# Differential attention: one projection with a shuffled rotary half, other banks, and the normalisation on ScalarE

## The diff under test

Queries and keys are projected once (three blocks of 128 rows where there were six), into bank 0; the value projection goes first, into bank 3, and has a semaphore of its own. The product with the sines is swapped by halves across partitions with a shuffle on VectorE between the first maxima and the first shift. The copies of the values on ScalarE come at the end of the turn before. The normalisation of xn moves to ScalarE (scale and offset per row) from turn 1 on. Both reciprocals are one instruction, and lambda goes into the last subtraction. The causal mask is added by two matmuls of 64 rows each instead of 128. The waits follow the new banks.

```diff
-        w_qk = sb("w_qk", [P, KC, 6 * P])
+        w_qk = sb("w_qk", [P, KC, 3 * P])
# ScalarE
-                if valid(t + 2):
-                    act.wait_ge(projected, t + 3)
-                    for b in range(2):
-                        for half in range(2):
-                            done = nc.scalar.copy(kept[64 * half:64 * half + 64, t + 2, b, :], ps[64 * b:64 * b + 64, 4, 3 * P:4 * P])
-                    done.then_inc(v_kept, 1)
...
                     take_probsT(0)
+                    if valid(t + 3) and started(t, 1):
+                        act.wait_ge(xT_psum, t + 3)
+                        nc.scalar.activation(xn[:], core.x[:, t + 3, :], ACT.Identity, bias=ln_offset[:, bass.ts(t + 3, 1)],
+                                             scale=ln.rstd[:, bass.ts(t + 3, 1)]).then_inc(xn_ready, 1)
                     take_probsT(1)
...
                     exponentials(1)
+                if valid(t + 3):
+                    act.wait_ge(v_projected, t + 4)
+                    for b in range(2):
+                        for half in range(2):
+                            done = nc.scalar.copy(kept[64 * half:64 * half + 64, t + 3, b, :], ps[64 * b:64 * b + 64, 3, 2 * P:3 * P])
+                    done.then_inc(v_kept, 1)
# VectorE
+SWAP_HALVES = [lane ^ (D_HD // 2) for lane in range(32)]
-                if valid(t + 3):
+                if valid(t + 3) and not started(t, 1):
...
-                    (ln if started(t, 1) else lead_ln).normalise(xn[:], t + 3).then_inc(xn_ready, 1)
+                    lead_ln.normalise(xn[:], t + 3).then_inc(xn_ready, 1)
...
                     dve.wait_ge(projected, t + 3)
-                    nc.vector.tensor_tensor(rot_b[:], ps[:, 5, 0:3 * P], rotary[:, 1], ALU.mult)
-                    dve.wait_ge(v_kept, t + 3)
-                    nc.vector.tensor_tensor(rot_a[:], ps[:, 4, 0:3 * P], rotary[:, 0], ALU.mult).then_inc(rot_parts, 1)
+                    nc.vector.tensor_tensor(rot_b[:], ps[:, 0, 0:3 * P], rotary[:, 1], ALU.mult).then_inc(rot_products, 1)
+                    nc.vector.tensor_tensor(rot_a[:], ps[:, 0, 0:3 * P], rotary[:, 0], ALU.mult).then_inc(rot_parts, 1)
+                    dve.wait_ge(rot_products, t + 3)
                 if valid(t + 1):
                     maxima(0)
                     bound(0)
+                if valid(t + 2):
+                    nc.vector.stream_shuffle(rot_c[:], rot_b[:], SWAP_HALVES).then_inc(rot_swaps, 1)
+                if valid(t + 1):
                     shift(0)
...
-                    nc.vector.tensor_tensor(rot[:], rot_a[:], rot_b[:], ALU.add).then_inc(rot_ready, 1)
+                    dve.wait_ge(rot_swaps, t + 3)
+                    nc.vector.tensor_tensor(rot[:], rot_a[:], rot_c[:], ALU.add).then_inc(rot_ready, 1)
...
-                    for r in range(2):
-                        nc.vector.reciprocal(pair(inv[:, r]), sums[r]).then_inc(inv_ready, 1)
-                    dve.wait_ge(inv_ready, 2 * t + 2)
+                    nc.vector.reciprocal(inv[:].rearrange("p r (g h) -> p r g h", h=2), sums).then_inc(inv_ready, 1)
+                    dve.wait_ge(inv_ready, t + 1)
...
-                    nc.vector.tensor_scalar(inv[:, 1], inv[:, 1], lam[:], None, ALU.mult).then_inc(inv_lam, 1)
...
-                    nc.vector.tensor_tensor(attn[:], part0[:], part1[:], ALU.subtract).then_inc(attn_ready, 1)
+                    nc.vector.scalar_tensor_tensor(attn[:], part1[:], minus_lam[:], part0[:], ALU.mult, ALU.add).then_inc(attn_ready, 1)
# TensorE
-                    for bank in banks:
-                        nc.tensor.matmul(ps[:, bank, :], ident_bf[:], causal[:], start=True, stop=False, skip_group_check=True)
+                    for half, bank in enumerate(banks):
+                        rows = slice(64 * half, 64 * half + 64)
+                        nc.tensor.matmul(ps[:, bank, :], causal_rows[rows], causal[rows], start=True, stop=False, skip_group_check=True)
...
                     pe.wait_ge(keys_ready, t + 2)
+                    if valid(t + 2):
+                        pe.wait_ge(v_kept, t + 3)
...
-                    if valid(t + 2):
-                        pe.wait_ge(rot_parts, t + 3)
                     score(1)
                 if valid(t):
                     turn_probs(1)
                     pe.wait_ge(values_ready, t + 1)
+                    if valid(t + 2):
+                        pe.wait_ge(rot_parts, t + 3)
...
                     pe.wait_ge(xT_ready, t + 4)
-                    if valid(t + 1):
-                        pe.wait_ge(shifted[1], t + 2)
-                    elif valid(t + 2):
-                        pe.wait_ge(rot_parts, t + 3)
...
-                    for m in range(6):
+                    for c in range(KC):
+                        done = nc.tensor.matmul(ps[:, 3, 2 * P:3 * P], xT[:, c * P:(c + 1) * P], w_v[:, c],
+                                                start=(c == 0), stop=(c == KC - 1))
+                    done.then_inc(v_projected, 1)
+                    if valid(t + 2):
+                        pe.wait_ge(rot_parts, t + 3)
+                    for m in range(3):
                         for c in range(KC):
-                            nc.tensor.matmul(ps[:, 4 + m // 3, (m % 3) * P:(m % 3 + 1) * P], w_qk[:, c, m * P:(m + 1) * P],
+                            done = nc.tensor.matmul(ps[:, 0, m * P:(m + 1) * P], w_qk[:, c, m * P:(m + 1) * P],
                                              xT[:, c * P:(c + 1) * P], start=(c == 0), stop=(c == KC - 1))
-                    for c in range(KC):
-                        done = nc.tensor.matmul(ps[:, 4, 3 * P:4 * P], xT[:, c * P:(c + 1) * P], w_v[:, c],
-                                                start=(c == 0), stop=(c == KC - 1))
                     done.then_inc(projected, 1)
```

More of the change, by code:

```diff
@@ L229, in differential_attention @@
         causal = sb("causal", [P, 8 * SEQ], BF16)
-        ident_bf = sb("ident_bf", [P, P], BF16)
+        causal_rows = sb("causal_rows", [P, P], BF16)
         lam_in = sb("lam_in", [P, 4, D_HD])
-        lam_prod, lam_dot, lam_exp, lam = sb("lam_prod", [P, 2, D_HD]), sb("lam_dot", [P, 2]), sb("lam_exp", [P, 2]), sb("lam", [P, 1])
+        lam_prod, lam_dot, lam_exp, lam, minus_lam = sb("lam_prod", [P, 2, D_HD]), sb("lam_dot", [P, 2]), sb("lam_exp", [P, 2]), sb("lam", [P, 1]), sb("minus_lam", [P, 1])
         rms_eps = sb("rms_eps", [P, 1])
+        ln_offset = sb("ln_offset", [P, TILES])
         xn, xT = sb("xn", [P, E]), sb("xT", [P, E])
-        rot_a, rot_b, rot = sb("rot_a", [P, 3 * P]), sb("rot_b", [P, 3 * P]), sb("rot", [P, 3 * P])
+        rot_a, rot_b, rot_c, rot = sb("rot_a", [P, 3 * P]), sb("rot_b", [P, 3 * P]), sb("rot_c", [P, 3 * P]), sb("rot", [P, 3 * P])
         keys = sb("keys", [P, D_HEADS // 2, P])
@@ L255, in differential_attention @@
             sem(n) for n in ("consts_set", "lam_ready", "lam_dots", "lam_exps", "wo_scaled", "lam_steps"))
-        xn_ready, xT_psum, xT_ready, projected, v_kept, rot_parts, rot_ready, values_ready, keys_ready = (
-            sem(n) for n in ("xn_ready", "xT_psum", "xT_ready", "projected", "v_kept", "rot_parts", "rot_ready", "values_ready", "keys_ready"))
+        xn_ready, xT_psum, xT_ready, v_projected, projected, v_kept, rot_parts, rot_ready, values_ready, keys_ready = (
+            sem(n) for n in ("xn_ready", "xT_psum", "xT_ready", "v_projected", "projected", "v_kept", "rot_parts", "rot_ready", "values_ready", "keys_ready"))
         scored, top_raw, top_ready, shifted, exp_done, probsT_psum, probsT_ready = (
             core.sems("da_" + n, 2) for n in ("scored", "top_raw", "top_ready", "shifted", "exp_done", "probsT_psum", "probsT_ready"))
-        heads_psum, headsT_ready, heads_rows, inv_ready, inv_lam, parts_ready, attn_ready, squares_ready, square_sums = (
-            sem(n) for n in ("heads_psum", "headsT_ready", "heads_rows", "inv_ready", "inv_lam", "parts_ready", "attn_ready", "squares_ready", "square_sums"))
+        heads_psum, headsT_ready, heads_rows, inv_ready, parts_ready, attn_ready, squares_ready, square_sums = (
+            sem(n) for n in ("heads_psum", "headsT_ready", "heads_rows", "inv_ready", "parts_ready", "attn_ready", "squares_ready", "square_sums"))
         rms_logs, rms_ready, scaled_ready, attnT_psum, attnT_ready, out_psum, x_ready, stats_done = (
@@ L268, in differential_attention @@
             sem(n) for n in ("first_scaled", "q_rows_ready", "q_highs", "q_step", "q_split", "q_stored", "stacked"))
-        projection_loaded = sem("projection_loaded")
+        projection_loaded, ln_offset_ready = sem("projection_loaded"), sem("ln_offset_ready")
+        rot_products, rot_swaps = sem("rot_products"), sem("rot_swaps")
         LOADS = 7 * 16
@@ L305, in _ @@
             for out, src in ((rotary[:], dram["rotary"]),
-                             (head_mask[:], dram["da_head_mask"]), (causal[:], dram["causal"]), (ident_bf[:], dram["ident_bf"]),
```

(31 more changed lines are left out.)

## What the kernel has to compute

```python
def _rotary(x, cos, sin):
    x1, x2 = (x[..., :d], x[..., d:])                     # d = 4
    return concatenate([x1 * c + x2 * si, -x1 * si + x2 * c], axis=-1)
q = (x @ Wq).reshape(B, T, 2 * H, HD)                     # H = 16, HD = 8, E = 256
k = (x @ Wk).reshape(B, T, 2 * HKV, HD)                   # HKV = 8
v = (x @ Wv).reshape(B, T, HKV, 2 * HD)
q, k = _rotary(q, cos, sin), _rotary(k, cos, sin)
q = transpose(q, (0, 2, 1, 3)) * HD ** (-0.5)
...
scores = nan_to_num(einsum('bhtd,bhsd->bhts', q, k)) + mask
p = softmax(scores, axis=-1).reshape(B, H, 2, T, T)
diff = p[:, :, 0] - lam * p[:, :, 1]
attn = einsum('bhts,bhsd->bhtd', diff, v)
attn = attn * rsqrt(mean(attn * attn, axis=-1, keepdims=True) + EPS) * g * (1.0 - LAMBDA_INIT)
return transpose(attn, (0, 2, 1, 3)).reshape(B, T, E) @ Wo
# x = x + _L0_attn_ref(_layernorm(x), ...), then the other operators on x
```

## Where the time went without the edit

| what | us |
| --- | --- |
| time, median of 3 runs (lowest to highest) | 1351.98 (1351.7 to 1354.19) |
| the profiled execution: time, span | 1352.31, 1349.9 |
| busy over the span: PE, VectorE, ScalarE, GpSimd | 1235.2, 965.7, 700.0, 453.9 |
| busy in 120 to 180 us of the span: PE, VectorE, ScalarE, GpSimd | 56.20, 51.24, 36.69, 29.26 |
| granted TensorE clock in 120 to 180 us | 1.00 |

### Its profile

How to read it: one execution, slowest core, us unless ns; L and a number is a source line. 1 busy time by engine, 2 the same in 40 slices (tenths; PEclk the granted TensorE clock), 3 DMA queues, 4 the chain that set the end, 5 groups by cost and what they waited for, 6 DMA issues and landing times. The chain is left out here.

```text
span 1349.9 us, 28014 instructions
## 1 busy us (share of the span) xinstructions
PE 1235.2 (92%) x10152; PEld 988.9 (73%) x10168; DVE 965.7 (72%) x1876; ACT 700.0 (52%) x1459; POOL 453.9 (34%) x537
## 2 busy tenths in 40 slices
PE   5999998888888878699799999999997899999998
PEld 4777676344444466599678787878787899999998
DVE  6888876888888475888577777868675658555555
ACT  2656655487878626200356666565654463333332
POOL 2334542355554314366553242323321211112210
PEclk9999999799999988899999999999999999999999
DMA  5110152023333030000400000000000300000001
GB/s 184 34 35 25 37 118 59 25 73 90 79 89 76 3 112 0 1 0 0 145 6 8 4 4 8 4 8 4 8 1 1 95 25 25 24 25 25 1 1 63
DMA packets 58656, 51.39 MB, mean 38 GB/s; under 512 B 9064, under 2 KB 50632, under 8 KB 58184
## 3 DMA queue, kind: packets, MB, share of 16 engines
q1 hardware_dynamic: 58574, 50.27, 13.2%
HBM read 38.32 MB, written 11.53 MB: 37 GB/s over the span
## 5 line engine op out<-in xcount | busy, mean ns | idle before, releaser
L824 DVE TENSOR_REDUCE fa_neg_max<-psum 128x2 f32<-128x512 f32 x256 | 163.3, 685 | 33.9 <-PE psum L997 33.3
L883 ACT ACTIVATE fa_probs<-psum 128x1024 f32<-128x1024 f32 x128 | 130.4, 1020 | 45.2 <-PE psum L1002 44.3
L1854 PE MATMUL psum<-mo_xT_high,mo_w_high 128*128 128x256 f32 x512 | 144.5, 282 | 1.7 <-DVE mo_xT_low L2688 1.6
L1854 PE MATMUL psum<-mo_xT_low,mo_w_high 128*128 128x256 f32 x512 | 144.2, 282 | 0.0
L1854 PE MATMUL psum<-mo_xT_high,mo_w_low 128*128 128x256 f32 x512 | 143.5, 280 | 0.0
L2520 ACT ACTIVATE mo_silu<-psum 128x256 f32<-128x256 f32 x128 | 49.1, 385 | 154.8 <-PE psum L1854 154.7
L2654 DVE TENSOR_TENSOR mo_mid<-mo_silu,psum 128x256 f32<-128x256 f32 x128 | 53.6, 420 | 92.8 <-ACT mo_silu L2520 92.7
L997 PE MATMUL psum<-stacks_k_stack,stacks_q_stack 48*128 48x256 bf16 x512 | 91.8, 283 | 17.6 <-DVE fa_neg_max L824 8.7
L1990 POOL TENSOR_TENSOR ga_probs<-ga_probs,ga_top 128x1024 f32<-128x1024 f32 x16 | 30.5, 1906 | 204.1 <-DVE ga_top L2144 204.1
L1854 PEld LDWEIGHTS psum<-mo_xT_high,mo_w_high 128*128 128x128 f32 x512 | 96.3, 188 | 2.2 <-DVE mo_xT_low L2688 1.8
L1854 PEld LDWEIGHTS psum<-mo_xT_low,mo_w_high 128*128 128x128 f32 x512 | 96.4, 188 | 0.0
(11 more groups left out here) (431 smaller groups left out, 3600.8 us busy)
## 6 DMA issues: line engine op xcount, KB each, us to landing
k_parts<-da_k_parts SPq DMA_DIRECT2D x96, 64.0 KB, 2.0
stacks_k_stack<-k_parts SPq DMA_DIRECT2D x32, 192.0 KB
q_parts<-stacks_parts SPq DMA_DIRECT2D x48, 64.0 KB, 2.0
stacks_q_stack<-q_parts SPq DMA_DIRECT2D x32, 96.0 KB
x<-in_x SPq DMA_DIRECT2D x4, 512.0 KB, 6.5
da_context<-in_ctx SPq DMA_DIRECT2D x4, 512.0 KB, 7.8
stacks_q_stack<-q_parts SPq DMA_DIRECT2D x32, 64.0 KB
fa_context<-in_ctx SPq DMA_DIRECT2D x16, 128.0 KB, 2.3
```

The source lines that it names most:

```text
L824: nc.vector.tensor_reduce(neg_max[:, b, :, head_at(h)], ps[:, h % 2, :].rearrange("p (q k) -> p q k", q=2), AX.X, ALU.max, negate=True).th ...
L883: nc.scalar.activation(probs[:, g].rearrange("p h k q -> p h (k q)"), ps[:, 2 + 2 * (g % 2):4 + 2 * (g % 2), :], ACT.Exp).then_inc(exp_don ...
L1854: done = nc.tensor.matmul(out, lhsT[i], rhs[j], start=start and k == 0, stop=stop and k == 2)
```

## On the chip

The edit hardly moved the run time (-0.26%).

The changed kernel takes 1349.07 us (median of 6 runs, 1346.73 to 1350.3) against 1352.53 us (1351.7 to 1354.87) for the kernel before, run beside it: a ratio of 0.9974, 95% interval 0.9963 to 0.9985. It is faster by 3.5 us, or 0.26%, where 21 us were forecast. The profiled execution took 1350.3 us with a span of 1348.3 us.

What follows compares the result with a forecast made beforehand. TensorE set the turn, VectorE close behind; afterwards both share it. Full turns give 17 to 18 us, first turns 3 to 4 us more, last turns little: 1352 - 21 = 1331 us, range 1324 to 1340.

Steps and rivals of the forecast that it cites:

- The ordinary turn: First sublayer, one of 16 pipelined tiles: a turn falls from 12.69 us by 1.3 to 1.5 us, shared by TensorE and VectorE.
- The projection of queries and keys: TensorE, each turn: half of the 24 instructions, which take 2.84 us together, are removed, saving 1.4 us.
- A pair of causal matmuls with 64 rows each: TensorE, score blocks: 64-row matmuls in different array halves save 0.2 us a block, 0.4 us a turn.
- The shuffle: VectorE, each turn: 384 elements from SBUF to SBUF, priced like the rotary addition of the same size, 0.55 us.
- the 10.8 us a turn: VectorE's busy time before, from 51.24 of 60 us over 120 to 180 us; 10.8 - 1.15 + 0.55 = 10.2 us after.
- The first turns: Start of the first sublayer: 3 to 4 us more gain, from half the weights to load and low-clock projections.
- The fear of a costly shuffle and of value copies that hold TensorE: First sublayer: shuffle 2.2 us or more, bank 3 copies hold TensorE; turn 13 us, kernel 1357 us; chance of slower 0.04.
- that twelve or thirteen turns are alike and each gives the saving of one: First sublayer: twelve or thirteen full turns, each 1.3 to 1.5 us shorter, give 17 to 18 us.

## Review

### Why the prediction was wrong, and where it was right

**The ordinary turn: right.** The first sublayer is a pipeline of turns, one for each tile, counted here by the tile whose values TensorE mixes in the turn. Twelve or thirteen of them (turns 0 to 12, the full ones) were to fall from 12.69 us by 1.3 to 1.5 us. In nine of them, turns 1 to 6, 8, 11 and 12, the turn fell to 11.24 to 11.39 us, and turn 0 from 11.70 to 10.31 us. The projection of queries and keys went from 24 instructions in 2.84 us to 12 in 1.50 us. A pair of causal matmuls with 64 rows each holds the score matmuls up by 0.32 us where the pair with 128 rows took 0.53 us. The shuffle takes 0.58 us, forecast 0.55; VectorE is 9.9 to 10.1 us busy in a turn, forecast 10.2. Two errors nearly cancel in that last number: the 10.8 us a turn that it starts from are a mean over a stretch with turn 7's extra work in it, where an ordinary turn had 10.6 to 10.7 us, and the last subtraction, now with lambda in it, takes 0.49 us where it took 0.75 us, which the forecast did not have.

**The first turns: right in size, with luck.** They were to gain 3 to 4 us more. In the profiled execution turn 0 starts at 29.00 us where it started at 32.73 us, 3.7 us earlier, and turns 0 to 6 give 10.0 us more. But in the profiled executions of the five kernels that were derived from the changed one, turn 0 started at 31.18 to 32.34 us, only 0.4 to 1.6 us earlier. In the one with GpSimd's splits spread, VectorE waited 1.61 us for a load of x for which it had not waited in the changed kernel. How much of the 3 to 4 us the change gives is open, with one execution of each.

**The fear of a costly shuffle and of value copies that hold TensorE: not borne out.** An ordinary turn shows no such wait.

**The step that failed: that twelve or thirteen turns are alike and each gives the saving of one.** Three are not, and they lost 10.5 us together. VectorE normalises four query tiles for the next sublayer in turn 7. GpSimd splits the same four tiles into bf16 parts, two at the end of its turn 8 and two at the end of its turn 9, which delays the values of turns 9 and 10. The old turn of 12.69 us had room for GpSimd's part (a wait of 0.28 us in turn 9) and nearly for VectorE's (turn 7 took 14.50 us). The new turn does not, and the change also moved ScalarE's cast, which starts GpSimd's chain, from 3.4 us ahead of the turn to 0.1 us ahead of it. Turns 7, 9 and 10 took 16.19, 17.11 and 17.38 us, 16.5 us more than three turns of 11.38 us; before, they took 14.50, 12.68 and 13.00 us, an excess of 2.1 us. These 14.4 us are the main cause of the shortfall of 17.5 us. Without them the profiled execution would have gained 22.2 us in the first sublayer, and not 7.8 us.

For turns 9 and 10 the cause is shown. With GpSimd's splits spread over four turns and nothing else changed, they took 11.74 us each and the kernel 1337.49 us (0.9885 of the kernel before, which took 1354.01 us). With only the cast put back ahead of the value copies they took 12.37 and 13.28 us, and the kernel 1340.63 us. The same spreading in the kernel before the change did nothing (0.9998). For turn 7 the cause is argued: with the query rows spread over four turns too, it still took 14.89 us, with the clock at 0.89. And 1.7 of its 16.19 us are absent in the kernel with GpSimd's splits spread, which leaves that turn as it is and ran it in 14.51 us at a clock of 1.00.

**What made the lumps dearer than their work: the granted clock.** In the long turns TensorE's granted clock was 0.80 to 0.89 of full speed; behind a wait of 3.74 us the 32 value matmuls took 3.68 us where they take 1.97 us, 1.2 and not 2.4 GHz. With dummy matmuls in the wait, which kept TensorE busy and left the values as late as they were, turn 9 took 14.62 us at a clock of 1.00, for 17.11 us. The forecast had no price for a fall of the clock. The Trainium skill, TensorE: Matmul & The Clock Gate, section "HAM oscillation — how this bites in real kernels", describes a wait for data that makes the next block of matmuls start at half clock; the trace agrees, with 3.68 and 1.97 us.

**The rest was lost behind the first sublayer, and its cause is only in part seen.** In the profiled executions the changed kernel entered the second sublayer 7.8 us early and its span ended 1.6 us early, so 6.2 us were lost there; by the medians, where 3.5 us of gain are left, it is some 4 us. From the start of the second sublayer to the end of the span:

| kernel | us |
| --- | --- |
| before | 1349.9 - 235.35 = 1114.6 |
| before, GpSimd's splits spread | 1349.1 - 234.48 = 1114.6 |
| after | 1348.3 - 227.59 = 1120.7 |
| after, cast put back ahead of the value copies | 1336.9 - 223.37 = 1113.5 |
| after, GpSimd's splits spread | 1332.5 - 219.18 = 1113.3 |
| after, splits and query rows spread | 1332.6 - 218.97 = 1113.6 |
| after, dummy matmuls in the waits (many, half as many) | 1361.6 - 241.37 = 1120.2; 1349.4 - 229.06 = 1120.3 |

None of these kernels differs in that part. It takes about 1114 or about 1120 us. The four runs of the kernel with the splits spread lie apart in a like way (1334.46, 1334.77, 1340.22 and 1340.49 us). So some 7 us of the difference between the profiled executions of the changed kernel and of the two with the cast put back or the splits spread lie in a part that no edit touches, and the lengths of the turns are firmer evidence for the cause than the times of the whole kernels.

Of the 6.2 us, 4.0 us go in the first 30 us of grouped attention. Its first DMA is issued 651.01 - 645.63 = 5.4 us earlier in the changed kernel than in the kernel before, but its keys get their bias only 675.16 - 673.75 = 1.4 us earlier. The windows from that first DMA on, in the kernel before and in the kernel after:

```profile
651.01:676.01 25.00, 20.21 (x119) 15.98 (x120) 13.21 (x24) 12.44 (x29) 14.83 (x10) 1.00 0.58 196
```

```profile
645.63:670.63 25.00, 19.40 (x98) 15.08 (x100) 14.11 (x23) 10.83 (x24) 12.73 (x9) 0.87 0.58 191
```

The bias of the keys on VectorE, in the kernel before and in the kernel after:

```profile
675.16 0.69 DVE L2128 TENSOR_TENSOR ga_k_raw<-psum,ga_bias_k 128x512 f32<-128x512 f32 x1 [1.84 <-PE psum L1854]
```

```profile
673.75 0.69 DVE L2143 TENSOR_TENSOR ga_k_raw<-psum,ga_bias_k 128x512 f32<-128x512 f32 x1 [3.40 <-PE psum L1869]
```

The granted clock is 1.00 in one and 0.87 in the other, for the same program. Whether the changed kernel falls into the longer path more often, or did so by chance in its six runs, is open; the kernel with the splits spread, which started the second sublayer earlier still and took 1113.3 us from there, shows that an earlier start does not by itself bring it.

### What to carry to other kernels

When a pipelined turn gets shorter, list the turns that are not like the others, turn by turn from the trace before (here one took 14.50 us among turns of 12.69 us, and another had GpSimd busy for 9.1 us where it was for 5.0): one-off work for a later stage, placed where the old turn had slack, comes out on the critical path when the slack goes, and must be spread again (here one tile a turn for two: 17.1 to 11.7 us). Follow too what a moved operation releases on an engine that seems idle: a cast that came late on ScalarE started GpSimd's chain 3 us late. Price a new wait of TensorE at more than its length where the clock can fall behind it (5.7 us for a wait of 3.7).

### What was not expected of the hardware

- The same wait did not always lower the clock. Turn 7, with the same extra work on VectorE, took 14.51 us at a granted clock of 1.00 with GpSimd's splits spread, 16.19 us at 0.89 in the changed kernel, and 17.23 us at 0.80 with the cast put back ahead of the value copies; TensorE's wait in it was 3.19, 3.20 and 3.09 us. The Trainium skill, TensorE: Matmul & The Clock Gate, Part 1, says that the point at which the clock rises to full speed under steady work varies from run to run of the same kernel. The three figures fit that, but they are of three kernels with one execution each and bear on a fall of the clock, so no run here tests it.
- Two causal matmuls of 64 rows, in different halves of the array, ran in 0.39 us for the pair where two of 128 rows took 0.59 us.
- A dummy matmul of 128 fp32 columns went to TensorE as two instructions, 54 in 6.29 us for 27 of them.
